# Attention bias in blocks of 8 queries on two row groups, single maxima beside the scores, and an earlier split of expert weights

### What does this kernel compute?

```python
q, k, v = heads(x @ Wq.T + bq), heads(x @ Wk.T + bk), heads(x @ Wv.T + bv)
scores = einsum('bihd,bjhd->bhij', q, k) / sqrt(8)
logits = (x @ rel_W[:, :d].T)[:, :, None, :] + (x @ rel_W[:, d:].T)[:, None, :, :] + rel_b
bias = einsum('bijk,hk->bhij', softmax(logits), logical_bias)       # three relations
weights = softmax(scores + sigmoid(gate) * bias)
x = x + einsum('bhij,bjhd->bihd', weights, v) @ Wo.T + bo
x = x + sum over the top-2 experts of (x1 * gelu(x2)) @ W2 + b2, (x1, x2) = LN(x) @ W1 + b1
```

### What does the change do?

- Bias blocks are of 8 queries (`IB` 8): a block's rows fill 64 rows, one half of the array, and a stack holds two blocks, one per side. A step has 16 bias matmuls of 64 rows and 64 columns. Half of them ("own") contract on the same rows as the products of their side; the "other" ones (crossing to the other rows) close the accumulation and are issued in the next step, so the values product comes two steps after the scores begin.
- A step with a pair of maxima is issued as `scores_beside_maxima`: matmuls of one side alternate with those of the other. VectorE reduces each maximum by itself (two of 512 instead of one of 1024). The pairs are placed one a step, two in each of the first two.
- The stacks are written by twice as many DMAs of half the size. GpSimd makes the high parts of the second query tile (VectorE did), ScalarE one of those of the first.
- Weights of experts 0 to 3 are loaded and split before the second tile's stacks are made, 4 to 7 after; these no longer wait for step 32. The router starts at step 46; steps inside a unit where outputs are handled move by one or two.

```diff
-IB = 16
-BLOCKS = P // IB
+IB = 8
+BLOCKS = P // IB // SIDES
...
+                for c in range(HALVES):
+                    stack_probabilities(0, c)
+                for e in range(E // QT):
+                    load_w1(e)
+                for c in range(HALVES):
+                    stack_probabilities(1, c)
+                for e in range(E // QT, E):
+                    load_w1(e)
                 sp.wait_ge(s["scores"], 2 * T)
                 sp.dma_start(w2s, ...)
-                for e in range(2, E):
-                    load_w1(e)
...
+                for e in range(E // QT):
+                    split_w1(e)
+                for c in range(HALVES):
+                    highs(1, c)
+                    lows(1, c)
                 pool.wait_ge(s["lo"], 2 * QT * HALVES)
-                for e in range(E):
+                for e in range(E // QT, E):
                     split_w1(e)
...
+                    for i, v in enumerate((1, 0)):
+                        m = SIDES * p + v
+                        dve.wait_ge(s["mxs"], MAXS * n + SIDES * p + i + 1)
+                        nc.vector.reduce_max(mx[:, m:m + 1], psM[:, v, :], AX_X).then_inc(s["mxused"], 1)
...
+                def bias(k, block, v, own):
+                    n, j = divmod(k, T)
+                    t, w = unit(n)
+                    c, jj = divmod(j, JC)
+                    rows = v if own else 1 - v
+                    side, b, at = slice(rows * SIDE, (rows + 1) * SIDE), w * UB + block, (SIDES * block + rows) * IB
+                    return nc.tensor.matmul(score_bank(k, v).rearrange("p (h i) -> p h i", h=HPS)[:, :, at:at + IB],
+                                            stacks[t, c][side, b, jj * P:(jj + 1) * P],
+                                            acur[side, t, b * H + HPS * v:b * H + HPS * (v + 1), :],
+                                            start=own and block == 0, stop=not own and block == UB - 1,
+                                            skip_group_check=True)
...
+                def scores_beside_maxima(k, n, p):
+                    one_maximum(n, p, 1)
+                    pe.wait_ge(s["own"], SIDES * k)
+                    for block in range(UB):
+                        bias(k - 1, block, 1, False)
+                    bias_waits(k)
+                    for block in range(UB):
+                        bias(k, block, 0, True)
+                    shift_ready(k)
+                    for gr in range(GROUPS):
+                        product(k, gr, 0)
+                        for block in range(2 * gr, 2 * gr + 2):
+                            if block < UB:
+                                ins = bias(k - 1, block, 0, False)
+                            else:
+                                bias(k, block - UB, 1, True)
+                        if 2 * gr + 2 == UB:
+                            ins.then_inc(s["scores"], 1)
+                    one_maximum(n, p, 0)
+                    for gr in range(GROUPS):
+                        product(k, gr, 1)
...
+                    pairs = PAIRS_AT[k]
+                    if k > 1 and pairs:
+                        scores_beside_maxima(k, *pairs[0])
+                        pairs = pairs[1:]
+                    else:
+                        if k > 0:
+                            other_biases(k - 1)
+                        if k > 1:
+                            own_biases(k)
+                        products(k)
+                    for of, p in pairs:
+                        two_maxima(of, p)
...
-                    if k > 0:
-                        times_v(k - 1)
+                    if k > 1:
+                        times_v(k - 2)
...
+        PAIRS_AT[max(_p // 2, _p - 2) if _n == 1 else T * (_n - 2) + ROWS_AT + _p].append((_n, _p))
...
-ROUTE_AT = {"token_statistics": 47, ...
+ROUTE_AT = {"token_statistics": 46, ...
```

More of the change, by code:

```diff
@@ L231, in layer @@
         kl = pst[:, 1, 2:4, :].rearrange("p a n -> p (a n)")
-        mx = sb("mx", [P, HPS, FC], F32, ctx)
+        mx = sb("mx", [P, MAXS], F32, ctx)
         mrow = sb("mrow", [P, HPS], F32, ctx)
@@ L267, in layer @@
                  "v_ps", "v", "v_ones", "b_ps", "ex", "add0", "add1", "add_last", "sum0", "sum1", "ln", "prob", "hi", "lo",
-                 "acur", "mxs", "mxused", "mrow", "zero_sh", "sh", "sh_ps", "shrow", "zero_o", "scores",
+                 "acur", "mxs", "mxused", "mrow", "zero_sh", "sh", "sh_ps", "shrow", "zero_o", "own", "scores",
                  "exps", "av", "osb", "o_ps", "den", "att", "attb", "aT_ps", "aT", "y_ps", "bo", "y", "st",
@@ L283, in layer @@
         K_INS = 16 * 3 * SIDES
-        UB = UQ // IB
-        ST_INS = 16 * 2 * UB
+        UB = UQ // IB // SIDES
+        ST_INS = 16 * 2 * SIDES * UB
         QSCALE = float(HD) ** -0.5
@@ L358, in stack_probabilities @@
                         sp.wait_ge(s["scores"], T + JC)
-                    for b in range(BLOCKS):
+                    for b in range(SIDES * BLOCKS):
                         for z in range(2):
-                            sp.dma_start(stacks[t, c][z * (P // 2):(z + 1) * (P // 2), b, :],
-                                         pp[b * IB:(b + 1) * IB, k % 2]).then_inc(s[f"st_in{c}{b // UB}"], 16)
+                            first = b % SIDES * SIDE + z * (SIDE // 2)
+                            sp.dma_start(stacks[t, c][first:first + SIDE // 2, b // SIDES, :],
+                                         pp[b * IB:(b + 1) * IB, k % 2]).then_inc(s[f"st_in{c}{b // SIDES // UB}"], 16)
                 sp.wait_ge(s["units"], 1)
@@ L373, in _ @@
                 for z in range(2):
[L374 to L378, removed]
+                    from_queries = a_dram[z].rearrange("(b v i) a h -> v (i a) b h", v=SIDES, i=IB)
+                    for v in range(SIDES):
+                        first = v * SIDE + z * (SIDE // 2)
+                        sp.dma_start(ast[first:first + SIDE // 2, :, :], from_queries[v]).then_inc(s["a_in"], 16)
                 def load_w1(e):
@@ L469, in lows, with highs @@
                                             ALU.subtract).then_inc(s["lo"], classes)
+                def highs(t, c):
+                    for w in range(P // UQ):
+                        pool.wait_ge(s[f"st_in{c}{w}"], ST_INS)
+                    for r in range(2):
+                        pool.wait_ge(s["prob"], 2 * half_of(t, c) + r + 1)
+                        nc.gpsimd.tensor_copy(parts_of(t, c)[:, r, 0, :], prob[:, t, c, r, :]).then_inc(s["hi"], 1)
                 def queries(n):
@@ L485, in _ @@
                     sums(0, c)
-                pool.wait_ge(s["a_in"], 16 * 2)
+                pool.wait_ge(s["a_in"], 16 * 2 * SIDES)
                 pool.wait_ge(s["acur"], 1)
@@ L501, in _ @@
                                         ALU.add).then_inc(s["bo"], 1)
-                lows(1, 0)
-                lows(1, 1)
                 b1 = C("b1").rearrange("p (e n) -> p e n", e=E)
@@ L515, in split_w1 @@
                     nc.gpsimd.tensor_tensor(w1p[:, e, 1, :], raw, w1p[:, e, 0, :], ALU.subtract).then_inc(s["w_lo"], 1)
+                pool.wait_ge(s["hi"], 2 * HALVES)
+                pool.wait_ge(s["lo"], 2 * HALVES)
+                for e in range(E // QT):
[3 more added lines that the diff above has]
+                    lows(1, c)
                 pool.wait_ge(s["lo"], 2 * QT * HALVES)
-                for e in range(E):
+                for e in range(E // QT, E):
                     split_w1(e)
@@ L572, in probabilities, with highs @@
                             step(t, c, r)
[L574 to L578, removed]
+                def highs(c, r):
+                    act.wait_ge(s["prob"], 2 * half_of(0, c) + r + 1)
+                    nc.scalar.copy(parts_of(0, c)[:, r, 0, :], prob[:, 0, c, r, :]).then_inc(s["hi"], 1)
                 def values(c):
@@ L604, in _ @@
                 probabilities(0, 0)
-                first_highs()
+                for r in range(2):
+                    highs(0, r)
                 values(0)
@@ L614, in _ @@
                 probabilities(0, 1)
+                highs(1, 0)
                 def shift_rows(n):
@@ L689, in _ @@
                         copy_outputs(n - 1)
-                    if n > 0 and j == 6:
+                    if n > 0 and j == OUT_TRANSPOSE_AT - 1:
                         copy_transposed(n - 1)
@@ L694, in _ @@
                         step(*which)
-                    if j == ROWS_AT and n + 1 < UNITS:
+                    if j == ROWS_AT - 1 and n + 1 < UNITS:
                         shift_rows(n + 1)
@@ L813, in highs, with maxima @@
                     dve.wait_ge(s["prob"], 2 * half_of(t, c) + r + 1)
-                    if t > 0:
-                        for w in range(P // UQ):
-                            dve.wait_ge(s[f"st_in{c}{w}"], ST_INS)
+                    dve.wait_ge(s["hi"], 2 * half_of(t, c) + r)
                     nc.vector.tensor_copy(parts_of(t, c)[:, r, 0, :], prob[:, t, c, r, :]).then_inc(s["hi"], 1)
```

(159 more changed lines are left out.)

2 lines of the change are left out of this document (removed).

### What does the profiler show before the change?

The page is one execution under the profiler, slowest core; times in us unless marked ns, Lnnn a source line. Parts: engine busy times, 40 slices in busy tenths (PEclk is TensorE's granted clock), DMA queues, the critical chain, the costliest instruction groups (busy, mean ns, idle before and its releaser), DMA issues.

```text
span 245.7 us, 6930 instructions; the slowest of 8 cores (237.2 to 245.7 us)
## 1 busy us (share of the span) xinstructions
PE 211.6 (86%) x2870; PEld 140.6 (57%) x2870; DVE 169.9 (69%) x381; ACT 142.6 (58%) x227; POOL 98.8 (40%) x96
## 2 busy tenths in 40 slices
PE   0289938999787979999999999979199999999995
PEld 0166313444254646566666666656167768998995
DVE  0888759489945767877877776769945347868663
ACT  2127964886622868578655655557057684655652
POOL 9901174556369950600099100699950002230000
PEclk9999985599867999999999999999779999999999
DMA  6600794057606770088818879134200000000000
GB/s 168 172 1 0 116 129 33 4 82 157 103 0 85 160 102 3 3 126 150 227 36 144 144 170 317 77 109 153 85 3 4 3 0 3 3 0 16 0 3 11
DMA packets 13615, 19.04 MB, mean 78 GB/s; under 512 B 4112, under 2 KB 6416, under 8 KB 13584
## 3 DMA queue, kind: packets, MB, share of 16 engines
q1 hardware_dynamic: 13440, 18.14, 36.8%
q10 hardware_dynamic: 144, 0.47, 0.8%
HBM read 8.45 MB, written 0.20 MB: 35 GB/s over the span
## 4 chain that ended last, share of the span: by engine, by line
PE 63%; DVE 24%; issue 5%; ACT 3%; DVEq 0%
PE psS L1222 11%; PE psO L1247 11%; DVE mx L830 7%; PE psS L1234 7%; PE psM L1186 6%; PE psM L1329 5%; PE psS L1316 4%; PE psS L1154 4%; DVE mx L823 3%; PE psM L1175 3%; DVE hid L1014 1%; PE psS L1141 1%; DVE rstd L137 1%; DVE prob L801 1%; PE psO L1162 1%
## 5 line engine op out<-in xcount | busy, mean ns | idle before, releaser
L628 ACT ACTIVATE xn<-psS 128x1024 f32<-128x1024 f32 x64 | 65.5, 1024 | 44.8 <-PE psS L1234 44.7
L830 DVE TENSOR_REDUCE mx<-psM 128x2 f32<-128x1024 f32 x48 | 58.8, 1226 | 25.7 <-PE psM L1186 25.4
L1247 PE MATMUL psO<-xn,V 128*17 128x128 f32 x1024 | 41.3, 280 | 0.1
L468 POOL TENSOR_TENSOR pp<-prob,pp 128x2048 f16<-128x2048 f32 (+1 forms) x5 | 16.8, 3366 | 42.2 <-DVE pp L817 35.7
L1222 PE MATMUL psS<-acur,pst 128*128 128x128 f16 x384 | 30.8, 226 | 0.0
L1247 PEld LDWEIGHTS psO<-xn,V 128*17 128x17 f32 x1024 | 22.8, 98 | 13.4 <-issue 11.4
L1222 PEld LDWEIGHTS psS<-acur,pst 128*128 128x128 f16 x384 | 23.3, 101 | 9.0 <-issue 8.6
L1234 PE MATMUL psS<-qb,kst 64*128 64x128 f16 x512 | 26.3, 224 | 0.0
L823 DVE TENSOR_REDUCE mx<-psM 128x1 f32<-128x512 f32 x32 | 20.5, 685 | 7.9 <-PE psM L1175 7.7
L1186 PE MATMUL psM<-kst,qb 64*128 64x512 f16 x96 | 19.2, 397 | 4.7 <-DVE mx L830 4.4
L1329 PE MATMUL psM<-pst,hid 128*128 128x128 f32 x128 | 21.1, 289 | 0.8 <-DVE xs L1027 0.5
(11 more groups left out here) (206 smaller groups left out, 334.7 us busy)
## 6 DMA issues: line engine op xcount, KB each, us to landing
pst<-pp SPq DMA_DIRECT2D x48, 128.0 KB, 3.8
ex<-pp SPq DMA_DIRECT2D x16, 128.0 KB, 3.8
xs<-w SPq DMA_DIRECT2D x4, 512.0 KB, 4.2
xT<-w SPq DMA_DIRECT2D x4, 512.0 KB, 4.5
kst<-pst SPq DMA_DIRECT2D x12, 128.0 KB, 4.5
xs<-x SPq DMA_DIRECT2D x4, 256.0 KB, 6.8
cst<-consts SPq DMA_DIRECT2D x1, 560.0 KB, 8.5
cst<-consts ACTq DMA_DIRECT2D x1, 456.5 KB, 5.1
```

Source lines behind the costliest of these rows:

```text
L628: nc.scalar.activation(ET[:, k % 2, :], psS[:, k % 2, :], ACT.Exp).then_inc(s["exps"], 1)
L830: nc.vector.reduce_max(mx[:, SIDES * gr:SIDES * (gr + 1), c], psM[:, :, :], AX_X).then_inc(s["mxused"], SIDES)
L1247: ins = nc.tensor.matmul(psO[32 * r:32 * r + VW, a * P:(a + 1) * P], V[:, j, at, :], ET[:, k % 2, at * P:(at + 1) * P], start=j == 0 and a ...
```

### How long did it take before?

| | before |
|---|---|
| time, median of 3 runs (range) | 247.49 us (245.58 to 248.39) |
| profiled execution: time / span of its slowest core | 247.47 / 245.7 us |
| TensorE busy | 211.6 us (86%) |
| VectorE busy | 169.9 us (69%) |
| ScalarE busy | 142.6 us (58%) |
| GpSimd busy | 98.8 us (40%) |
| chain that ended last: TensorE / VectorE / issue / ScalarE | 63 / 24 / 5 / 3% |
| exponential of a step (L628), 64 | 1024 ns each |
| maxima of a pair (L830), 48 | 1226 ns each |
| single maxima of the first unit (L823), 32 | 685 ns each |

### What was predicted before the run?

TensorE, working through its queue in order, was taken to set the pace of the 64 score steps. 247.5 - 16.6 (steps) + 4 (3 lost slack, 1 late stacks) - 1.5 (stall) gives about 233.5 us, range 226 to 243.

### Faster or slower?

The kernel now needs 11.1% more time.

The changed kernel takes 274.75 us (median of 4 runs, 273.53 to 275.93) against 247.49 (245.58 to 248.39): 1.111 times the time of before, interval 1.103 to 1.119. The profiled execution's slowest core spans 271.7 us; the mean granted TensorE clock is 0.87 to 0.89 on all cores (0.94 to 0.97 before).

A forecast was written before the change was run, and what follows sets the result against it.

The forecast's parts named there:

- The steps: 64 score steps on TensorE: 46 steps save 0.33 us each by overlapping maxima, 18 others 0.08, together 16.6 us.
- The way to slower that I named: Score steps: sixteen short biases take 0.74 us instead of 0.55, maxima not overlapped; 12 us more, 259 us; slower 0.12.
- The stacks: Stacks of the second query tile, now behind four splits of weights, may arrive late: 1 us given back.
- The early split: Four splits of weights now precede the second query tile's stacks, which may arrive late: 1 us given back.
- The router: Stall of 5.17 us at the transposed tokens, VectorE's root beside GpSimd's splits: 1.5 us of gain counted.

### Why was the prediction wrong?

Forecast: 233.5 us, 226 to 243, faster. Measured: 274.75, 11% slower. The main cause is the queue of SyncE, which issues the DMAs that write the bias's stacks (the operands that hold its probabilities). Blocks of 8 queries made 32 DMAs of 64 KB of each stack instead of 16 of 128 KB; one went out every 0.87 us in both kernels, so a stack took 28 us instead of 14, and TensorE waited 9.2, 12.7 and 13.4 us, 35.2 in all, for three of the four stacks. With only these DMAs made as large again (16 of 128 KB; the bias then mixes the wrong queries at equal work) the changed kernel took 234.4 us, 40 us less. That twice the number is enough, without fewer partitions, showed in the kernel before: with its stack DMAs cut in two by columns, each still over 16 partitions, a stack took 23.0 instead of 14.0 us, as it did cut by partitions (23.1).

- **The steps.** I had put the saving at 16.6 us, by 1.45 us for a step with maxima and 1.37 for one without, where the kernel before took 1.81 and 1.45. (From 1.81 to 1.45 is 0.36 a step; I had counted 0.33, so my own paces give 18 us.) They measure 1.53 and 1.13 to 1.29. With large DMAs the stretch from the first to the last exponential is 113.5 us instead of 125.9: 12.4 saved, where the forecast's net was 14. The mechanism (short biases two at a time, maxima beside the other side's matmuls) holds as a whole; its two parts were not measured apart. The way to slower that I named, a short bias at a whole product's 0.046 us, did not happen: sixteen short biases take 0.34 to 0.51 us in the late steps (0.021 to 0.032 each), eight long ones had 0.55.
- **The stacks.** This is the step that failed. I gave 1 us to the second tile's stacks arriving late, and nothing to the first tile's; the waits measured 26.0 us for the second tile's and 9.2 for the first's. The diff said that there were twice as many DMAs; their number stands nowhere in my sum. I priced them by their bytes, which stayed, and did not ask what an issue costs. The trace of before gave a sign of it: 16 issues of 128 KB in 14.0 us, and two loads of four times the size (512 KB) whose issue took 0.56 and 0.62 us, no longer. Nor did I compare 64 issues at that pace, 56 us from 50 us on, with the start of step 8, 90 us in the kernel before.
- **The early split.** I saw that it stood in front of the second tile's stacks, but priced only the work. The loads of weights wait in SP's queue behind the first tile's stacks; GpSimd idled 29 us for them and made the second tile's parts only after four splits: 30 us in which SP issued no stack. With loads and splits put back and the small DMAs kept, the kernel took 249.1 us, 25.6 less. With large DMAs the early split costs nothing: 234.4 us with it, 239.1 without. So it makes the slow issue cost more, and is no loss by itself.
- **The router.** I had counted 1.5 us off a wait of 5.2 us for the transposed tokens. That wait is gone, but the last four splits, late with the queue, fell on VectorE's next chain for the router, which took 14.1 us instead of 7.4, and TensorE waited 6.8 us for it. In the changed kernel an operation of VectorE on one column took up to 1.99 us beside a split and ended with GpSimd's operation; between two operations of GpSimd the same line took 0.16:

```profile
207.47 2.14 POOL L523 TENSOR_TENSOR prob<-xs,prob 128x1024 f16<-128x1024 f32 x1
207.62 1.99 DVE L137 SCALAR_TENSOR_TENSOR rstd<-newton,rstd 128x1 f32<-128x1 f32 x1
...
210.04 0.16 DVE L137 SCALAR_TENSOR_TENSOR rstd<-newton,rstd 128x1 f32<-128x1 f32 x1
```

In sum: 35.2 us of waits for stacks less 12.4 us saved in the steps are 22.8 of the 27.3. The other 4.5 were not taken apart. Part may be the router's wait, 6.8 us instead of 5.2, and part the clock: after TensorE had stood idle for 9 to 13 us, its granted clock was 0.50 (the lower level, 1.2 GHz) in the 3 us behind each of the three waits, and the sixteen matmuls of a values product took 1.05 us at 181.3 us and 0.56 at 186.1, where the clock was back at 1.00.

The Trainium skill ("DMA: Bandwidth & Descriptors", section "Issuing engines are not separate DMA queues") calls the time to start a DMA "usually small relative to the DMA itself". For one DMA the kernel before agrees, 0.70 us of issue (median) against 3.8 to landing. For 32 in one queue the issues add up while the landings overlap: 23 us for a stack when the kernel before had its DMAs cut in two.

What stays open: why a DMA of 64 KB from 8 partitions goes out every 0.87 us in the changed kernel and every 0.72 in the kernel before cut in two, with the same shortest issue (0.682 us); the difference lies in single longer issues, up to 1.3 us. The changed kernel reads the same 8 partitions twice in a row, the cut kernel in turn with 8 others; no run tested whether this order matters. So 23 of the changed kernel's 28 us a stack are explained by the number of DMAs, and 5 are not. Large DMAs that also bring each query to its own rows were not tried, nor a second engine's queue.

### What carries over to other kernels?

When a change makes tiles smaller, count the DMAs as well as the bytes, multiply their number by the interval between issues that the trace shows, and hold the product against the moment at which the consumer needs the data. An in-order queue that carries two kinds of transfer couples them: work placed earlier helps only if nothing slow stands before it, and nothing urgent behind it. Test a change of several parts as a square, each part with and without the other: here the small DMAs cost 40 us with the early split and 10 without it (249.1 against 239.1), and the early split 26 us with small DMAs and nothing with large ones.

### What was not expected of the hardware?

An issue of a stack DMA on SyncE's queue took at least 0.54 us from 16 partitions, for 64 KB as for 128 KB, and 0.68 us from 8 partitions (64 KB). Halving the DMAs' size lengthened a stack of equal bytes from 14.0 to 23.1 us (cut by partitions) and 23.0 (by columns), with the DMA engines' share falling from 0.80 to 0.45 and 0.56.

A small operation of VectorE (128 rows, one column) that takes 0.16 us lasted up to 1.99 us beside GpSimd's splits of weights, and ended when GpSimd's operation did (at 209.61 us, both of them). Why it waits is not shown.
